# Stack rows of 8 KB in one piece, and three stack loads in place of six

**Trace summary.** How to read it: one execution, slowest core, us unless ns; L and a number is a source line. 1 busy time by engine, 2 the same in 40 slices (tenths; PEclk the granted TensorE clock), 3 DMA queues, 4 the chain that set the end, 5 groups by cost and what they waited for, 6 DMA issues and landing times.

```text
span 605.1 us, 19951 instructions
## 1 busy us (share of the span) xinstructions
PE 497.0 (82%) x7168; PEld 373.3 (62%) x7168; DVE 433.6 (72%) x1193; ACT 354.5 (59%) x868; POOL 378.3 (63%) x516
## 2 busy tenths in 40 slices
PE   2547789897899979898989799998999798989771
PEld 2305567675677657676767577776776576756440
DVE  2255556787688868787879687886888786876645
ACT  1111467667477657676676657776776676654640
POOL 2313246777377647777777666775777575766652
PEclk9966899899799989999999988998999998997875
DMA  8487957529254755556282819183656565460000
GB/s 268 103 134 233 170 85 124 116 44 163 41 111 67 103 74 89 89 74 105 42 110 54 124 43 127 37 117 60 90 88 90 88 89 90 58 95 11 10 10 18
DMA packets 93388, 55.16 MB, mean 91 GB/s; under 512 B 8916, under 2 KB 91500, under 8 KB 93292
## 3 DMA queue, kind: packets, MB, share of 16 engines
q1 hardware_dynamic: 90428, 52.58, 51.3%
q10 hardware_dynamic: 2864, 1.31, 1.0%
HBM read 37.07 MB, written 16.80 MB: 89 GB/s over the span
## 4 chain that ended last, share of the span: by engine, by line
PE 67%; issue 16%; POOL 7%; DVE 4%; DMA 2%; ACTq 1%; SPq 1%; ACT 1%; POOLq 0%; DVEq 0%
PE p_qkv L721 9%; PE p_pv L810 8%; PE p_qkv L731 7%; PE p_misc L877 5%; PE p_x L776 5%; PE p_y L797 4%; PE p_x L769 4%; PE p_y L798 4%; PE p_a L742 2%; PE p_a L822 2%; PE p_misc L860 2%; PE p_qkv L851 2%; PE p_a L707 2%; PE p_a L744 2%; POOL pr L432 2%
## 5 line engine op out<-in xcount | busy, mean ns | idle before, releaser
L583 ACT ACTIVATE pr<-p_y 128x512 f32<-128x512 f32 x224 | 124.6, 595 | 66.1 <-PE p_y L798 63.8
L1150 DVE TENSOR_REDUCE mtok<-p_x 128x3 bf16<-128x480 f32 (+1 forms) x192 | 109.3, 585 | 60.5 <-PE p_x L776 54.3
L460 POOL TENSOR_TENSOR dif<-local,rem 128x272 f32<-128x272 f32 x32 | 30.9, 965 | 111.8 <-DVE local L1188 111.8
L432 POOL TENSOR_SCALAR_AFFINE_SELECT pr<-pr 128x512 f32<-128x512 f32 x128 | 89.6, 701 | 11.4 <-ACT pr L585 8.8
L442 POOL TENSOR_TENSOR rstd<-ve,half 128x1 f32<-128x1 f32 x96 | 58.3, 607 | 49.5 <-DVE ve L1070 49.4
L436 POOL TENSOR_SCALAR_AFFINE_SELECT pr<-pr 128x512 f32<-128x512 f32 x112 | 81.9, 731 | 0.0
L797 PE MATMUL p_y<-qst,kst 112*128 112x128 bf16 x448 | 67.2, 222 | 7.7 <-ACT pr L583 4.8
L798 PE MATMUL p_y<-qst,kst 112*128 112x128 bf16 x512 | 73.4, 221 | 0.0
L721 PE MATMUL p_qkv<-hT,wqk 128*128 128x256 f32 x256 | 67.7, 411 | 2.2 <-DVE qkf L1102 1.3
L810 PE MATMUL p_pv<-pr,vp 128*18 128x128 f32 x1920 | 68.4, 284 | 1.2 <-POOL pr L432 0.7
L769 PE MATMUL p_x<-edge,ident_bf 128*32 128x192 bf16 (+1 forms) x672 | 43.8, 250 | 28.5 <-issue 28.5
(11 more groups left out here) (131 smaller groups left out, 1104.5 us busy)
## 6 DMA issues: line engine op xcount, KB each, us to landing
qst<-scr_q SPq DMA_DIRECT2D x96, 128.0 KB, 4.8
kst<-scr_k SPq DMA_DIRECT2D x96, 128.0 KB, 4.4
scr_q<-terms SPq DMA_DIRECT2D x16, 384.0 KB, 2.8
scr_k<-terms SPq DMA_DIRECT2D x16, 384.0 KB, 6.4
out_y<-y SPq DMA_DIRECT2D x32, 128.0 KB, 2.0
x_all<-in_x SPq DMA_DIRECT2D x3, 1024.0 KB, 8.9
pr<-in_wmod SPq DMA_DIRECT2D x1, 1024.0 KB, 9.0
x_all<-in_x SPq DMA_DIRECT2D x1, 768.0 KB, 5.4
```

Source lines behind the costliest of these rows:

```text
L432: ins = pool.affine_select(out=own, in_=own, compare_op=ALU.is_ge, fill=0.0, base=-1, pattern=[[0, 4], [1, P]], channel_multiplier=-1)
L583: act.activation(pr[:, 2 * i:2 * i + 2, :, :], src, ACT.Exp).then_inc(exp_done[i], 1)
L1150: dve.tensor_reduce(mtok[:, KS + h0:KS + h1], p_x[i % 2][:, 0:(h1 - h0) * w].rearrange("p (h n) -> p h n", n=w), AX_X, ALU.max, negate=Tru ...
```

**Old kernel.**

| | before |
|---|---|
| time, median of 3 (range) | 607.0 us (604.92 to 607.2) |
| profiled execution: time / span | 606.81 us / 605.1 us |
| TensorE busy / mean granted clock | 497.0 us (82%) / 0.924 |
| VectorE, ScalarE, GpSimd busy | 433.6, 354.5, 378.3 us |
| SyncE's queue (q1): packets, MB, share of 16 engines | 90428, 52.58, 51.3% |
| q stack loads: number, KB each, median us to landing | 96, 128.0, 4.8 |
| k stack loads | 96, 128.0, 4.4 |
| q term stores | 16, 384.0, 2.8 |
| k term stores | 16, 384.0, 6.4 |
| chain that ended last | TensorE 67%, issue 16%, GpSimd 7%, DMA 2% |

**Task.**

```python
qkv = x @ qkv_w + qkv_b
q, k, v = jnp.split(qkv, 3, axis=-1)
local = _local_attention(heads(q), heads(k), heads(v))
    # scores = einsum('bhnqd,bhnkd->bhnqk', qb, kb) * scale; mask; softmax; @ vb
h = _layernorm(x, axis=-1) * (1 + ca) + sa
x = x + ga * _L0_attn_ref(h, ...)
h = _layernorm(x, axis=-1) * (1 + cb) + sb
x = x + gb * _L0_ffn_ref(h, ...)     # layer norm
```

**Modification.** The columns of the q and k projections are permuted on the host so that output partition d*8+g of block j holds element d of head 2g+j. The scratch becomes three terms of 128 rows of 1 KB, in which element d of all 16 heads is 8 KB in one piece. The k terms are kept in reverse order, so that the six blocks of a stack are three runs of terms: q 0,1,2 | 0,1 | 0 against k 2,1,0 | 1,0 | 0. Each run is one load, of 48, 32 and 16 rows. The q stack's rows are 8 KB in one piece in SBUF too; the k stack's are 16 pieces of 512 bytes, one for each head. The waits count three loads in place of six.

```diff
-Q_TERMS = (0, 0, 0, 1, 1, 2)
-K_TERMS = (0, 1, 2, 0, 1, 0)
+RUNS = ((0, 3), (1, 2), (2, 1))
+NRUN = len(RUNS)
...
-        scr = [nc.dram_tensor(f"scr_{c}", (3 * KC, P, 2 * P), BF16, kind="Internal").ap() for c in "qk"]
+        scr = [nc.dram_tensor(f"scr_{c}", (3, P, KC * 2 * P), BF16, kind="Internal").ap() for c in "qk"]
...
+        def term(half, s):
+
+            return terms[:, half, 2 - s if half else s, :, :]
...
-                sp.wait_ge(stack_loaded[half], halves(r - 2, 16 * NTERM))
-                sp.dma_start(scr[half].rearrange("t p n -> p t n"), terms[:, half, :, :, :].rearrange("p s b n -> p (s b) n"))\
+                sp.wait_ge(stack_loaded[half], halves(r - 2, 16 * NRUN))
+                sp.dma_start(scr[half].rearrange("t p n -> p t n"), terms[:, half, :, :, :].rearrange("p s b n -> p s (b n)"))\
...
-                for i in range(NTERM):
+                row0 = 0
+                for skip, terms_in in RUNS:
+                    rows_ = terms_in * HD
+                    src = scr[half][skip:skip + terms_in] if half else scr[half][0:terms_in]
+                    src = src.rearrange("t (d g) n -> (t d) (g n)", d=HD)
                     if half:
-                        dst = kst[i * HD:(i + 1) * HD, :, n:n + 2, :].rearrange("d h r n -> d h (r n)")
+                        dst = kst[row0:row0 + rows_, :, n:n + 2, :].rearrange("d h r n -> d h (r n)")
+                        src = src.rearrange("d (h n) -> d h n", h=H)
                     else:
-                        dst = qst[i * HD:(i + 1) * HD, n // 2 % 2, :, :]
-                    s0 = (K_TERMS if half else Q_TERMS)[i] * KC
-                    sp.dma_start(dst, scr[half][s0:s0 + KC].rearrange("b (h d) n -> d (b h) n", d=HD))\
-                      .then_inc(stack_loaded[half], 16)
+                        dst = qst[row0:row0 + rows_, n // 2 % 2, :, :].rearrange("d h n -> d (h n)")
+                    sp.dma_start(dst, src).then_inc(stack_loaded[half], 16)
+                    row0 += rows_
...
-    qk_b = a["L0_attn_qkv_b"][:2 * D].reshape(2 * KC, P).T
+    order = np.arange(D).reshape(H // KC, KC, HD).transpose(1, 2, 0).ravel()
+    order = np.concatenate([order, D + order])
+    qk_b = a["L0_attn_qkv_b"][order].reshape(2 * KC, P).T
+    qkv_w = np.concatenate([a["L0_attn_qkv_w"][:, order], a["L0_attn_qkv_w"][:, 2 * D:]], 1)
```

More of the change, by code:

```diff
@@ L304, in _ @@
                 sp.sem_inc(terms_stored[p], 16 * Y_BASE)
-                sp.sem_inc(stack_loaded[p], 16 * NTERM * Y_BASE)
+                sp.sem_inc(stack_loaded[p], 16 * NRUN * Y_BASE)
             sp.dma_start(ct[:, :, :], c_t).then_inc(loaded_c, 16)
@@ L415, in res1 @@
                 half = t % 2
-                pool.tensor_tensor(qkf[:, half, :, :], qkf[:, half, :, :], terms[:, half, 0, :, :], ALU.subtract)\
+                pool.tensor_tensor(qkf[:, half, :, :], qkf[:, half, :, :], term(half, 0), ALU.subtract)\
                     .then_inc(res_ready, 1)
@@ L422, in part3 @@
                 half = t % 2
-                pool.tensor_tensor(terms[:, half, 2, :, :], qkf[:, half, :, :], terms[:, half, 1, :, :], ALU.subtract)\
+                pool.tensor_tensor(term(half, 2), qkf[:, half, :, :], term(half, 1), ALU.subtract)\
                     .then_inc(part3_ready, 1)
@@ L561, in part1 @@
                 act.wait_ge(terms_stored[half], halves(t - 2, 16))
-                act.activation(terms[:, half, 0, :, :], qkf[:, half, :, :], ACT.Copy).then_inc(part1_ready, 1)
+                act.activation(term(half, 0), qkf[:, half, :, :], ACT.Copy).then_inc(part1_ready, 1)
             def part2(t):
@@ L567, in part2 @@
                 act.wait_ge(res_ready, done(t))
-                act.activation(terms[:, half, 1, :, :], qkf[:, half, :, :], ACT.Copy).then_inc(part2_ready, 1)
+                act.activation(term(half, 1), qkf[:, half, :, :], ACT.Copy).then_inc(part2_ready, 1)
             def shift(t):
@@ L754, in scores @@
                     for half in range(2):
-                        pe.wait_ge(stack_loaded[half], halves(t + half, 16 * NTERM))
+                        pe.wait_ge(stack_loaded[half], halves(t + half, 16 * NRUN))
                 pe.wait_ge(s_max[(i - 2) % NS], done(t if i >= 2 else t - 1))
@@ L1403 @@
         "sel": np.repeat(np.eye(H, dtype=np.uint32) * np.uint32(0x3F803F80), P // 2, 1).reshape(H, H, P // 2).view(np.float32),
-        "qkv_w": a["L0_attn_qkv_w"],
+        "qkv_w": np.ascontiguousarray(qkv_w),
         "rq_w": a["L0_attn_rq_w"],
```

**Outcome.** Change in run time: -5.1%.

The kernel after took 576.75 us (median of 4 runs, 572.17 to 581.36), the kernel before 606.82 us (median of 4). The ratio is 0.9485, 95% interval 0.9426 to 0.9545: faster by 5%, about 30 us. The profiled executions compare in the same way, 574.9 against 605.1 us of span.

What follows compares the result with a forecast made beforehand. TensorE was taken to set the pace, stalled at even slots by the late k stack; 1.4 us a pair times 11 gives 15 us, other pairs a us or two, less some clock: about 592 us, range 582 to 603.

Steps and rivals of the forecast that it cites:

- the stall as the k stack landing late: At the even slots' opening scores: 28.5 us lost in 11 waits, 3.02 us in the one read around 340 us.
- the whole stall isn't won: Even slots: the V projection still waits for ScalarE's shift, so a pair saves 2.6 minus about 1.2, or 1.4 us.
- the forecast's 1.2 us: Part of each even-slot stall not won, because the V projection waits for ScalarE's shift anyway.
- 15 us for the stalls: Even slots with stalls: 1.4 us saved in a pair, times 11.
- a us or two for the other pairs: Pairs other than the 11 counted with stalls: a us or two more saved.
- A busier TensorE gives some back through its clock: TensorE's clock: with less idle time, some of the gain is lost again; no size given.
- three links: Chain from q loads through k store to k loads: each link shortened, 3 to 6 us in all, covering 3.02 us.
- The first link: SyncE's queue: three q load issues in place of six free it about 2 us earlier, with the store's data ready.
- The second: k store, in 1 KB pieces beside a q load over sooner: nears 3.0 us and not 5.8.
- The third: k loads, still written in 512-byte pieces: bytes gain little, but the last issue comes about 1.3 us sooner.
- The forecast's way to the other side: 48-row load, 384 KB, spreads badly over DMA engines: 16 k stacks each 0.7 us later, about 618 us; slower 0.07.

**Why the prediction was wrong: the direction held, the size was half.**

**The main cause.** The kernel went from 606.8 to 576.8 us because the k stack now lands in time. Two stacks, q and k, go through DRAM for each pair of tiles, and TensorE's scores at the opening of an even slot need both. The k terms are stored right behind the issue of the q loads, and this store lands 1.0 us behind the last q load before and after alike. With q's pieces of 8 KB in three loads the q load takes 6.9 us and not 8.9, so the k store takes 4.5 us and not 6.4, and the k stack lands 0.3 us ahead of the even slot and not 2.3 us behind its opening. TensorE then loses neither the stall nor the stretch at half clock that followed many of the stalls. With q alone changed the kernel took 578.3 us, with k alone 607.8, with the whole change 576.8, where before it took 606.8. With q's pieces cut back to 512 bytes and its three loads kept it took 610.0 us, and the kernel before 609.9 us beside it.

**The forecast had the stall as the k stack landing late: right.** In the slot that it read, the last k load lands at 347.42 us and TensorE starts at 347.51. TensorE's 28.5 us of waits at the scores fell to 3.9 us.

**It had that the whole stall isn't won, because the V projection waits for ScalarE's shift (its copy of the row maxima into the q stack): right, and near in size.** After the change the V projection waits in nearly every slot, 1 us or so each (29.4 us in 28 waits; 18.0 in 16 before, 15 of them in odd slots). A slot with a stall of 3.01 us at full clock lasted 1.77 us longer than the same slot without one, where the stall less the forecast's 1.2 us gives 1.8. The forecast gave 15 us for the stalls and a us or two for the other pairs. The steady part of the kernel became 28.1 us shorter; 13.7 us are clock, by the next point, if each us withheld counts as one, and 14.4 us are left for all waits.

**"A busier TensorE gives some back through its clock": this is the step that failed.** The sign was wrong. The granted clock rose from 0.924 to 0.949, since idle TensorE, not busy TensorE, preceded the lower level: behind a stall of 3.02 us, and 1.7 us of matmuls at 2.4 GHz, the matmuls ran for nearly 3.5 us at 1.2 GHz. Seven of the 11 such stretches before began in or behind a stall at the stacks. All together they withheld 22.2 us before and 8.5 us after, 13.7 us that the forecast of 592 us lacks; 592 less 13.7 is 578.3 us, near the 576.8 measured. That the clock is a cost of its own was shown by filling the head of each even slot of the kernel before with 13 matmuls: the stacks came as late as ever, the stretches fell from 11 to 2, and the kernel gained 7.3 us (ratio 0.988, 0.981 to 0.995) in spite of the extra work. It could have been read ahead: two even slots with the same stall lasted 18.87 us at a mean clock of 0.91 and 17.05 us at 1.00.
The Trainium skill, "TensorE: Matmul & The Clock Gate", section "HAM oscillation — how this bites in real kernels", tells of a wait for a DMA that leaves the next matmuls at half clock, with a penalty of half the throttled time. By that rule a stretch of 3.4 us costs 1.7 us, and the trace agrees: of the two slots with the same stall, the one with such a stretch took 1.8 us more.

**The forecast shortened the way of the k stack at three links, by 3 to 6 us in all: it came to 2.2 us.** The first link was the queue, freed 2 us earlier where the k terms are ready; but the k store was issued 2.5 us into its slot before and after in the median, as soon as GpSimd's third term is ready, so this gave nothing in 10 of 15 pairs and 0.7 to 1.9 us in the other five. The second was the shorter k store beside a shorter q load. It was real, but came to 4.5 us and not near 3. The third was the last k issue, 1.3 us sooner for three issues fewer; it came 0.8 us sooner (1.92 us for three issues, 2.76 for six), and little of that reached the landing: with k alone changed the k load took 8.1 us against 8.3. The stack landed 2.3 us behind the opening of the even slot in the median, and the V projection's wait hides 1.2 us or so, so even 2.2 us sufficed, with a few waits of 0.5 us left. That the stall is covered was therefore right by luck: two of the three links were mostly missing.

**The forecast's way to the other side, a request of 48 rows that lands late because its rows spread badly (618 us), did not come true, but its opposite showed.** It is loads of few rows that were slow. With 8 KB rows in six loads of 16 for both stacks the kernel took 616.3 us, slower than before, with a k load of 9.6 us; with q alone in that form, and a k load of 8.3 us, it took 591.6 us, against 578.3 with q in three loads (ratios 0.953 to 0.968 and 0.944 to 0.958, which overlap; the q load took 8.0 us against 6.9). The Trainium skill, "SBUF — State Buffer", section "Door 1: The DMA port swizzle (why `[64,N]` ≈ `[32,N]`)", states that a load's bandwidth depends on how many of 16 ports its partitions reach, 4 for partitions 0 to 15 and 8 for 0 to 31, with no more up to 63. The trace agrees in direction, with a k store of 5.6 us behind loads of 16 rows and 4.7 us behind loads of 48, 32 and 16; but with 512-byte pieces the same three loads gained nothing in time, so ports alone do not tell it, and no run here isolates them.

**What to carry to other kernels.**

Where a store is on the critical chain, look at what is in flight ahead of it in its queue: that transfer's pieces can set the store's time, as q's set that of the k store (6.4 us and 4.5 us). Price a stall of TensorE as its length less what the next wait hides, plus the stretch at the lower clock behind it, read from slots with equal stalls and unequal clocks. When pieces are made larger, keep many rows in each load; here large pieces alone brought part of the gain and few loads alone none (for q: 578.3 us with both, 591.6 and 610.0 us with one of them).

**What the runs showed of the hardware that was not expected.**

- The number of packets hardly tells the load on the engines. With 8 KB pieces for q alone, six loads gave 61244 packets and 47.7% of the engines' time over 592.3 us; three gave 60476 packets and 44.2% over 575.5 us: 4520 against 4070 us of engine time (share times span times 16) for the same bytes in nearly the same pieces. With both stacks in that form it is 4600 us for six loads and 3808 us for three.
- Beside the same six q loads of 8 KB rows, six k loads from rows of 8 KB took 3.8 us to issue and 9.6 us to the scores' start; from rows of 512 bytes 2.8 and 8.3 us. Both are written in pieces of 512 bytes, and only the layout of k in DRAM differs. The cause wasn't isolated.
- A stall of 3.01 us left the clock at 1.00, and one of 2.40 us was followed by a stretch at the lower level that withheld 1.7 us. Two stretches, one before and one after the change, followed a wait of only 1.27 and 1.26 us for the shift. The length of the idle time alone does not decide.
- With q's 512-byte pieces in three loads the k load took 9.0 us and not 8.3, though nothing of k differs from the kernel with q's 8 KB pieces in six loads, where it took 8.3. This stays open.
